# The experts' first bias: from a product on TensorE to a broadcast row added on VectorE

## The chip, the core and the metric

The kernel runs on one core of one Trainium2 chip. The metric is the device time of one execution in microseconds. Before the change the median of three runs is 451.1 us (449.95, 451.1 and 452.25). The profile is of one further execution, which took 448.92 us, of which 447.1 us are its span.

## What is computed

The kernel is three layers on x of shape 8 x 192 x 16 x 16 in float32: a convolutional attention, a performer attention and a mixture of experts. The change lies in the third. It has 2048 tokens of 192 channels; each token goes to 2 of 8 experts, and each expert is two matrices with biases and a GELU between them:

```python
for e in range(E):
    h = jax.nn.gelu(x_flat @ w1[e] + b1[e], approximate=False)   # w1[e] 192 x 768, b1[e] 768
    y = h @ w2[e] + b2[e]                                        # w2[e] 768 x 192, b2[e] 192
    out = out + combine[:, e:e + 1] * y
```

The kernel computes only the chosen experts: it gathers the tokens by expert and adds the weighted results back.

## The kernel before

**Stages.** The first layers and the choice of experts take the first 225 us. There `schedule()` writes out one order of steps that every engine's program goes through. Meanwhile GpSimd (POOL) cuts each expert's weights in a high and a low part, so that products of float32 accuracy can be made from several products on TensorE (PE); all of them lie in `w_all` by the time the experts start.

**The expert loop.** It has NT = 39 tiles of up to 128 gathered tokens of one expert (`expert_of[j]` names it; the engines that need it read it into a register). One tile goes through these steps:

- POOL gathers the tile's rows from DRAM into `z_in` (`gather`, line 679), up to four tiles ahead.
- PE transposes them into bank 0 (`slot_columns`, 1320), ScalarE (ACT) writes the high part `zs_hi` (`slot_rows`, 778), VectorE (DVE) the low part `zs_lo` (`slot_low`, 1046).
- PE makes the hidden layer (`hidden`, 1339 to 1344): two halves of 384 columns, each five products of the split parts and a sixth, line 1344, which adds the first bias: its stationary operand is a column of `expert_row` that is 1 for the rows of the expert in `b12_hl`, its moving operand is the split bias itself. The two halves of tiles j and j+1 lie in four banks.
- ACT takes GELU of each half out of its bank into `h_f` (`gelu`, 786).
- PE transposes `h_f` into banks 5 and 6 (`hidden_columns`, 1355), ACT writes the high part `h_hi` (`high_part`, 795), DVE the low part `h_lo` (`low_part`, 1054).
- PE makes the second product in bank 7 (`project`, 1367, 1368), with the second bias as a last product (1369). DVE adds up its two halves into `y_sb` (`result_rows`, 1062), and POOL scatters the rows to DRAM (`scatter`, 688).

**The order.** Each engine does its part in program order, staggered over the tiles. In iteration j PE does `slot_columns(j+2)`, `hidden(j+1)`, `hidden_columns(j)` and `project(j-1)`; ACT does `slot_rows(j+2)`, `gelu(j+1)` and `high_part(j)`; DVE does `slot_low(j+2)`, `low_part(j)` and `result_rows(j-1)`. POOL's program is one loop of gathers and scatters. SyncE (SP) issues the plain DMAs; in the expert loop it has none and waits at line 560 for the last scatters, after which it loads the scattered rows back (`y_back`, 563), and DVE adds them to the tokens, PE transposes, and SP stores.

**Before the loop.** SP loads both biases of all experts twice into `b12_raw` (522); POOL clears and splits `b12_hl` (579, 598 to 602), which holds up SP's first load of `w2` (544). `head_mask` is a tile of its own; it is used in the first layers, last in the step "kv" (925, 926). POOL's cut of expert 6 waits for that step (617).

Of the kernel before, what the change touches and what calls it, by code (L numbers as in the profile page):

```python
# [5 lines left out]
F32 = mybir.dt.float32  # L6
# [49 lines left out]
Y_RING = 3  # L56
ZC = 2 * P


# [110 lines left out]
def conv_attn_moe_kernel(nc, x_rows, x_tok, w_qkv0, wc_t, gamma, w_kqv, b_kq, b_v, w_feat, proj_t, proj_b, gate_w,  # L170
# [8 lines left out]
    with ExitStack() as ctx:  # L179
# [21 lines left out]
        ident = sb("ident", [P])  # L201
        head_mask = sb("head_mask", [HA, AUG])
        own_rows = sb("own_rows", [2])
# [13 lines left out]
        rank = sb("rank", [TT, E])  # L217
        b12_hl = sb("b12_hl", [F + C], F32R)
        numbers_sb = sb("numbers_sb", [P + 36])
# [54 lines left out]
        kp, at = place(at, "kp", [2 * VQ, C])  # L274
        kqv_raw, at = place(at, "kqv_raw", [2, 3 * C])
        assert at <= 7 * own
        z_tok, at = place(7 * own, "z_tok", [Z_RING, 2, C])
# [10 lines left out]
        w1_raw, at = place(8 * own, "w1_raw", [2, F])  # L288
        b12_raw, _ = place(at, "b12_raw", [F + C])
        w2_raw, after_raw = place(at, "w2_raw", [KT, C])  # L290
# [19 lines left out]
        zs_lo, at = place(at, "zs_lo", [2, 2 * P], F32R)  # L310
        z_in, at = place(at, "z_in", [G_RING, ZC])


# [28 lines left out]
        ld_w2 = sem("ld_w2")  # L342
        ld_b12 = sem("ld_b12")
        z_zero = sem("z_zero")
# [49 lines left out]
        w_split = sem("w_split")  # L394
        b12_split = sem("b12_split")
        mask_done = sem("mask_done")
# [7 lines left out]
        zs_hi_done = sem("zs_hi_done")  # L404
        zs_lo_done = sem("zs_lo_done")
        h_filled = sem("h_filled")
        gelu_done = sem("gelu_done")
# [79 lines left out]

        HALF = F // 2

        block = ctx.enter_context(nc.Block())  # L490
# [3 lines left out]
        def _(sp):  # L494
# [26 lines left out]
            for rows in (slice(0, E), slice(32, 32 + E)):  # L521
                sp.dma_start(b12_raw[rows], b12).then_inc(ld_b12, 16)
            sp.dma_start(numbers_sb[:], numbers).then_inc(ld_const2, 16)
# [15 lines left out]
            def load_w2(e):  # L539
                if e:  # L540
                    sp.wait_ge(w_split, PIECES * e)
                else:
                    sp.wait_ge(b12_split, 4)
                sp.dma_start(w2_raw[:], w2_k[e]).then_inc(ld_w2, 16)
# [3 lines left out]
            for step, i in order:  # L548
                if step == "load1":
                    load_w1(i)  # L550
                elif step == "load2":
                    load_w2(i)
                elif step == "zstore":
                    m = BATCH + i
                    sp.wait_ge(z_done, 2 * (m + 1))
                    rows = z_rows[1 + 2 * P * i:1 + 2 * P * (i + 1)].rearrange("(k p) c -> p k c", p=P)
                    sp.dma_start(rows[:, :, 0:C], z_tok[:, m % Z_RING]).then_inc(z_stored[m % Z_RING], 16)
                    sp.dma_start(rows[:, :, C:], z_tok[:, m % Z_RING, :, P:]).then_inc(z_stored[m % Z_RING], 16)
            for k in range(Y_RING):
                sp.wait_ge(scattered[k], 16 * len(range(k, NT, Y_RING)))  # L560
# [12 lines left out]
        def _(pool):  # L573
# [4 lines left out]
            nc.gpsimd.memset(minus_half[:], -0.5).then_inc(ones_done, 1)  # L578
            nc.gpsimd.memset(b12_hl[:].bitcast(F32), 0.0).then_inc(b12_split, 1)

# [13 lines left out]
            nc.gpsimd.memset(all_ones[:], 1.0).then_inc(mask_done, 1)  # L594
            pool.wait_ge(ld_b12, 32)
            pool.wait_ge(b12_split, 1)
            pool.wait_ge(mask_done, 2)
            nc.gpsimd.tensor_copy(b12_hl[0:E], b12_raw[0:E]).then_inc(b12_split, 1)
            pool.wait_ge(b12_split, 2)
            nc.gpsimd.tensor_copy(b12_hl[32:32 + E], b12_raw[32:32 + E]).then_inc(b12_split, 1)  # L600
            pool.wait_ge(b12_split, 3)
            nc.gpsimd.tensor_tensor(b12_hl[32:32 + E], b12_raw[32:32 + E], b12_hl[32:32 + E].bitcast(F32),
                                    ALU.subtract).then_inc(b12_split, 1)
            pool.wait_ge(b12_split, 4)

            def region_free(e):

                if e == 0:
                    pool.wait_ge(filled, JOB["qkv", HH // 4 - 1, 0] + 1)
                elif e <= 2:  # L610
                    pool.wait_ge(attn_filled, G)
                elif e == 3:
                    pool.wait_ge(filled, JOB["t0", BATCH - 1, 0] + 1)
                elif e <= 5:
                    pool.wait_ge(filled, JOB["qf", NCH - 1, 1] + 1)
                    pool.wait_ge(v_done, BATCH)
                elif e == 6:
                    pool.wait_ge(filled, JOB["kv", BATCH - 1, 0] + 1)
                else:
                    pool.wait_ge(filled, JOB["gate", BATCH - 1, 0] + 1)  # L620
                    for k in range(Z_RING):
                        pool.wait_ge(z_stored[k], 32 * len([m for m in range(BATCH, 2 * BATCH) if m % Z_RING == k]))
# [81 lines left out]
        def _(act):  # L704
            for step, i in order:
# [43 lines left out]
                elif step == "feat":  # L749
# [8 lines left out]
                    if i == 0:  # L758
                        act.wait_ge(b12_split, 4)
                    if i >= QQ:  # L760
# [19 lines left out]
            def gelu(j):  # L780

                for half in range(2):
                    act.wait_ge(h_filled, 2 * j + half + 1)
                    if j >= 2:
                        act.wait_ge(ht_filled, 2 * (j - 1))
                    nc.scalar.activation(h_f[:, j % 2, half * HALF:(half + 1) * HALF], hid_bank(j, half)[:, 0:HALF],  # L786
                                         ACT.Gelu).then_inc(gelu_done, 1)

# [25 lines left out]
        def _(dve):  # L814
# [228 lines left out]
            def slot_low(j):  # L1043
# [3 lines left out]
                                        ALU.subtract).then_inc(zs_lo_done, 1)  # L1047

            def low_part(j):

# [15 lines left out]
            for j in range(-1, NT + 1):  # L1066
                if j + 2 < NT:
                    slot_low(j + 2)
                if 0 <= j < NT:
                    low_part(j)  # L1070
# [15 lines left out]
        def _(pe):  # L1086
# [242 lines left out]
            def hidden(j, e):  # L1329
# [3 lines left out]
                for half in range(2):  # L1333
                    if j >= 2:
                        pe.wait_ge(gelu_done, 2 * (j - 2) + half + 1)
                    dst = hid_bank(j, half)[:, 0:HALF]
# [5 lines left out]
                    mm(dst, hi[:, P:], c, start=False, stop=False)  # L1342
                    mm(dst, lo[:, P:], c, start=False, stop=False)  # L1343
                    mm(dst, expert_row[:, j:j + 1].broadcast_to([P, P]), b12_hl[:, at:at + HALF],  # L1344
                       start=False, stop=True).then_inc(h_filled, 1)

# [11 lines left out]
            def project(j, e):  # L1358
# [4 lines left out]
                for f in range(KT):  # L1363
# [4 lines left out]
                    mm(dst[:, 0:C], h_lo[:, j % 2, f], both[:, 0:C], start=False, stop=False)  # L1368
                mm(dst[:, 0:C], expert_row[:, j:j + 1].broadcast_to([P, P]), b12_hl[:, F:], start=False,  # L1369
                   stop=True).then_inc(y_filled, 1)  # L1370

            pe.wait_ge(w_split, PIECES * E)
            pe.wait_ge(b12_split, 4)
            pe.wait_ge(expert_done, 2)
# [98 lines left out]
```

## Time and profile before

| | us |
|---|---|
| median of the runs (three) | 451.1 |
| profiled execution | 448.92 |
| its span | 447.1 |
| PE, PEld, DVE, ACT, POOL busy in the span | 386.5, 326.2, 221.1, 146.5, 183.6 |
| expert loop, first to last transpose of gathered rows (lines 1320), and its last scatter | 229.0 to 406.6; 424.10 |
| mean granted TensorE clock, share of full speed | 0.857 |

PE is TensorE at products and transposes, PEld its loads of the stationary operand, which lie beside the products. A row of the timeline is start, duration, engine, line, operation, out<-in, shapes and count, and in square brackets how long the engine stood idle before it and what ended that. Products on PE overlap: the time that one takes in a row of them is the distance of two starts, not its duration. A row of a group is line, engine, operation, out<-in, shapes and count, then busy us and mean ns, then the idle time before. "q" after an engine's name is its instruction queue.

### The profile page before, as it was taken

The numbers are of one execution on the slowest core, as the hardware profiler recorded it, in microseconds if no ns is written. First come the engines' busy times: TensorE is split into PE (matmuls) and PEld (weight loads), VectorE is DVE, ScalarE is ACT, GpSimd is POOL, SyncE is SP. The second block draws the span as 40 slices with busy tenths as digits, with TensorE's granted clock in tenths as the row PEclk, the third lists the DMA queues.
The fourth block names the chain that finished last, engine by engine and source line by source line (L and its number), as shares of the span: only waits on it lengthen the run. The fifth ranks groups of instructions, "written<-read, shape, count | busy, mean of one in ns | idle before, by whom it ended". The sixth has DMA issues, their size and how long they took to land.

```text
span 447.1 us, 6970 instructions
## 1 busy us (share of the span) xinstructions
PE 386.5 (86%) x2255; PEld 326.2 (73%) x2255; DVE 221.1 (49%) x503; ACT 146.5 (33%) x321; POOL 183.6 (41%) x185
## 2 busy tenths in 40 slices
PE   7989989899999999620549999999999999999625
PEld 4755454687786677520539999999999999999513
DVE  0054466596451387969743344344344344343335
ACT  1135531324422222100024444444434434443113
POOL 1294005159820378889052434434434434412200
PEclk8555988689999999855558999999999999999955
DMA  6934000002410056560020111111111111210076
GB/s 161 246 124 125 1 1 1 0 1 82 125 43 0 8 164 165 152 165 31 0 72 23 52 54 43 51 54 44 51 54 41 51 54 43 51 29 20 28 234 198
DMA packets 26587, 31.79 MB, mean 71 GB/s; under 512 B 6161, under 2 KB 21594, under 8 KB 26554
## 3 DMA queue, kind: packets, MB, share of 16 engines
q1 hardware_dynamic: 22810, 22.39, 17.6%
q0 software_dynamic: 3744, 8.95, 6.7%
q8 instruction: 21, 0.34, 0.3%
q14 instruction: 12, 0.10, 0.1%
HBM read 23.83 MB, written 7.50 MB: 70 GB/s over the span
## 4 chain that ended last, share of the span: by engine, by line
PE 45%; DVE 8%; DMA 3%; issue 1%; POOL 0%; ACT 0%; SPq 0%; ACTq 0%; DVEq 0%; POOLq 0%
PE bank L1367 10%; PE bank L1355 6%; PE bank L1368 5%; PE bank L1339 3%; PE bank L1343 3%; PE bank L1342 3%; PE bank L1344 3%; PE bank L1341 3%; PE bank L1340 3%; PE bank L1320 2%; DVE t_tok L1080 2%; PE bank L1310 2%; DMA y_back<-y_rows 2%; DMA y_rows<-y_sb,to_row 1%; PE bank L1369 1%
## 5 line engine op out<-in xcount | busy, mean ns | idle before, releaser
L688 POOL DMA_INDIRECT y_rows<-y_sb,to_row x39 | 38.5, 986 | 106.1 <-DVE y_sb L1062 102.9
L1054 DVE TENSOR_TENSOR h_lo<-bank,h_hi 128x384 fp32r<-128x384 f32 x78 | 39.9, 553 | 82.3 <-ACT h_hi L795 82.3
L1367 PE MATMUL bank<-w_all,h_hi 128*128 x234 | 71.8, 369 | 0.8 <-DVE y_sb L1062 0.7
L1368 PE MATMUL bank<-w_all,h_lo 128*128 x234 | 58.6, 250 | 0.0
L786 ACT ACTIVATE h_f<-bank 128x384 f32<-128x384 f32 x78 | 38.4, 492 | 50.8 <-PE bank L1344 50.8
L679 POOL DMA_INDIRECT z_in<-z_rows,from_row x39 | 37.9, 973 | 30.9 <-DVE from_row L1022 14.2
L1367 PEld LDWEIGHTS bank<-w_all,h_hi 128*128 128x128 f32 x234 | 44.0, 188 | 1.2 <-issue 1.2
L1368 PEld LDWEIGHTS bank<-w_all,h_lo 128*128 128x128 f32 x234 | 44.7, 191 | 0.0
L778 ACT CAST zs_hi<-bank 128x256 fp32r<-128x256 f32 x39 | 14.6, 375 | 84.9 <-PE bank L1320 84.9
L662 POOL TENSOR_SCALAR var_eps<-mean_var 128x2 f32<-128x2 f32 x16 | 3.9, 246 | 75.8 <-DVE mean_var L880 75.8
L795 ACT CAST h_hi<-bank 128x384 fp32r<-128x384 f32 x78 | 33.4, 486 | 1.5 <-PE bank L1355 1.5
L1062 DVE TENSOR_REDUCE y_sb<-bank 128x192 f32<-128x384 f32 x39 | 21.8, 558 | 23.2 <-PE bank L1369 23.2
L1355 PE MATMUL bank<-ident,h_f 128*128 128x128 f32 x234 | 31.9, 272 | 0.0
L1339 PE MATMUL bank<-w_all,zs_hi 128*128 x78 | 30.2, 388 | 0.5 <-issue 0.5
L1355 PEld LDWEIGHTS bank<-ident,h_f 128*128 128x128 f32 x234 | 27.9, 140 | 1.2
L1344 PE MATMUL bank<-b_hl,expert_row 128*128 128x384 f32 x78 | 26.7, 342 | 0.0
L1340 PE MATMUL bank<-w_all,zs_lo 128*128 x78 | 26.7, 342 | 0.0
L1342 PE MATMUL bank<-w_all,zs_hi 128*128 x78 | 26.6, 341 | 0.0
L1341 PE MATMUL bank<-w_all,zs_hi 128*128 x78 | 26.6, 341 | 0.0
L1343 PE MATMUL bank<-w_all,zs_lo 128*128 x78 | 26.6, 341 | 0.0
L1046 DVE TENSOR_TENSOR zs_lo<-bank,zs_hi 128x256 fp32r<-128x256 f32 x39 | 16.6, 425 | 9.3 <-ACT zs_hi L778 6.9
L649 POOL TENSOR_TENSOR w_all<-w_raw,w_all 128x1152 fp32r<-128x1152 f32 x8 | 21.0, 2620 | 0.4
(201 smaller groups left out, 849.8 us busy)
## 6 DMA issues: line engine op xcount, KB each, us to landing
w_raw<-in_w_dram SPq DMA_DIRECT2D x8, 576.0 KB, 4.2
w_raw<-in_w_dram SPq DMA_DIRECT2D x8, 384.0 KB, 3.5
w_raw<-in_w_dram SPq DMA_DIRECT2D x16, 192.0 KB, 3.9
y_back<-y_rows SPq DMA_DIRECT2D x8, 384.0 KB, 7.7
t_tok<-in_x_tok_dram SPq DMA_DIRECT2D x1, 1536.0 KB, 8.0
z_rows<-z_tok SPq DMA_DIRECT2D x8, 192.0 KB, 2.6
xa<-in_x_rows_dram SPq DMA_DIRECT2D x4, 256.0 KB, 4.3
out_dram<-out_a SPq DMA_DIRECT2D x8, 128.0 KB, 2.0
```

What stands on the lines that cost most here:

```text
L688: nc.gpsimd.indirect_dma_start(out=y_rows, out_offset=bass.IndirectOffsetOnAxis(ap=to_row[:, j:j + 1], axis=0), in_=y_sb[:, j % Y_RING], i ...
L786: nc.scalar.activation(h_f[:, j % 2, half * HALF:(half + 1) * HALF], hid_bank(j, half)[:, 0:HALF], ACT.Gelu).then_inc(gelu_done, 1)
L1054: nc.vector.tensor_tensor(h_lo[:, j % 2, three], bank[5 + half][:, 0:HALF].rearrange("p (k t) -> p k t", k=3), h_hi[:, j % 2, three].bitca ...
L1339: mm(dst, hi[:, 0:P], a, start=True, stop=False)
L1340: mm(dst, lo[:, 0:P], a, start=False, stop=False)
L1341: mm(dst, hi[:, 0:P], b, start=False, stop=False)
L1342: mm(dst, hi[:, P:], c, start=False, stop=False)
L1343: mm(dst, lo[:, P:], c, start=False, stop=False)
L1344: mm(dst, expert_row[:, j:j + 1].broadcast_to([P, P]), b12_hl[:, at:at + HALF], start=False, stop=True).then_inc(h_filled, 1)
L1355: ins = nc.tensor.transpose(bank[5 + half][:, k * P:(k + 1) * P], h_f[:, j % 2, f * P:(f + 1) * P], ident[:])
L1367: mm(dst, h_hi[:, j % 2, f], both, start=(f == 0), stop=False)
L1368: mm(dst[:, 0:C], h_lo[:, j % 2, f], both[:, 0:C], start=False, stop=False)
```

## The change

The sixth product of each half is gone, and `b12_hl` shrinks to the second bias, `b2_hl`. In the loop SP reads `expert_of[j]` and loads the bias of each half, 384 numbers of one row of DRAM, to all 128 partitions, into a ring `b_in` of three; load n waits until the sum of load n-3 is done. DVE adds it to the half's bank and writes `h_f` (`add_bias(j+1)`, between `slot_low(j+2)` and `low_part(j)`), and ACT takes GELU of `h_f` in place. A bank is free for the tile after next when the sum has been taken, no longer when GELU has. `head_mask` moves into the region that expert 6's weights take later, so that cut waits for the "kv" step's last operation on DVE.

```diff
+HALF = F // 2
+B_RING = 3
-        head_mask = sb("head_mask", [HA, AUG])
-        b12_hl = sb("b12_hl", [F + C], F32R)
+        b2_hl = sb("b2_hl", [C], F32R)
+        head_mask, at = place(at, "head_mask", [HA, AUG])
+        b_in, at = place(at, "b_in", [B_RING, HALF])
...
-                sp.dma_start(b12_raw[rows], b12).then_inc(ld_b12, 16)
+                sp.dma_start(b2_raw[rows], b12[:, F:]).then_inc(ld_b2, 16)
...
+            sp.wait_ge(expert_done, 1)
+            for j in range(NT):
+                e = sp.value_load(expert_of[0:1, j:j + 1], min_val=0, max_val=E - 1)
+                for half in range(2):
+                    n = 2 * j + half
+                    if n >= B_RING:
+                        sp.wait_ge(h_sum, n - B_RING + 1)
+                    bias = b12[bass.ds(e, 1), half * HALF:(half + 1) * HALF]
+                    sp.dma_start(b_in[:, n % B_RING], bias.broadcast_to([P, HALF])).then_inc(ld_b1[n % B_RING], 16)
             for k in range(Y_RING):
                 sp.wait_ge(scattered[k], 16 * len(range(k, NT, Y_RING)))
...
                 elif e == 6:
-                    pool.wait_ge(filled, JOB["kv", BATCH - 1, 0] + 1)
+                    pool.wait_ge(kv_done, 2 * BATCH)
...
             def gelu(j):
                 for half in range(2):
-                    act.wait_ge(h_filled, 2 * j + half + 1)
-                    if j >= 2:
-                        act.wait_ge(ht_filled, 2 * (j - 1))
-                    nc.scalar.activation(h_f[:, j % 2, half * HALF:(half + 1) * HALF], hid_bank(j, half)[:, 0:HALF],
-                                         ACT.Gelu).then_inc(gelu_done, 1)
+                    act.wait_ge(h_sum, 2 * j + half + 1)
+                    h = h_f[:, j % 2, half * HALF:(half + 1) * HALF]
+                    nc.scalar.activation(h, h, ACT.Gelu).then_inc(gelu_done, 1)
...
+            def add_bias(j):
+                for half in range(2):
+                    n = 2 * j + half
+                    dve.wait_ge(h_filled, n + 1)
+                    dve.wait_ge(ld_b1[n % B_RING], 16 * (n // B_RING + 1))
+                    if j >= 2:
+                        dve.wait_ge(ht_filled, 2 * (j - 1))
+                    nc.vector.tensor_tensor(h_f[:, j % 2, half * HALF:(half + 1) * HALF], hid_bank(j, half)[:, 0:HALF],
+                                            b_in[:, n % B_RING], ALU.add).then_inc(h_sum, 1)
...
                 if j + 2 < NT:
                     slot_low(j + 2)
+                if j + 1 < NT:
+                    add_bias(j + 1)
                 if 0 <= j < NT:
                     low_part(j)
...
                     if j >= 2:
-                        pe.wait_ge(gelu_done, 2 * (j - 2) + half + 1)
+                        pe.wait_ge(h_sum, 2 * (j - 2) + half + 1)
...
-                    mm(dst, lo[:, P:], c, start=False, stop=False)
-                    mm(dst, expert_row[:, j:j + 1].broadcast_to([P, P]), b12_hl[:, at:at + HALF],
-                       start=False, stop=True).then_inc(h_filled, 1)
+                    mm(dst, lo[:, P:], c, start=False, stop=True).then_inc(h_filled, 1)
```

## Rows read from the trace of the kernel before

**Rows 1.** The page: busy time by engine; the last chain, by line.
```profile
PE 386.5 (86%) x2255; PEld 326.2 (73%) x2255; DVE 221.1 (49%) x503; ACT 146.5 (33%) x321; POOL 183.6 (41%) x185
PE bank L1367 10%; PE bank L1355 6%; PE bank L1368 5%; PE bank L1339 3%; PE bank L1343 3%; PE bank L1342 3%; PE bank L1344 3%; PE bank L1341 3%; PE bank L1340 3%; PE bank L1320 2%; DVE t_tok L1080 2%; PE bank L1310 2%; DMA y_back<-y_rows 2%; DMA y_rows<-y_sb,to_row 1%; PE bank L1369 1%
```
**Rows 2.** Windows: length, each engine's busy us (instructions), clock, DMA share, GB/s.
```profile
230.00:240.00 10.00, 8.75 (x39) 8.24 (x40) 1.43 (x4) 4.58 (x10) 3.69 (x4) 0.65 0.24 67
253.86:258.63 4.77, 4.77 (x36) 4.74 (x34) 2.00 (x4) 2.11 (x5) 1.97 (x2) 1.00 0.16 48
```
**Rows 3.** The chain of waits inside one tile: start, us, what.
```profile
292.31 0.18 PE bank L1339
...
294.23 0.17 PE bank L1344
294.40 0.66 PE bank L1355 x6
```
**Rows 4.** The timeline of one tile: ACT, DVE, PE's last bias product.
```profile
302.30 0.42 DVE L1046 TENSOR_TENSOR zs_lo<-bank,zs_hi 128x256 fp32r<-128x256 f32 x1
302.94 0.49 ACT L786 ACTIVATE h_f<-bank 128x384 f32<-128x384 f32 x1 [0.67 <-PE bank L1344]
303.61 0.34 PE L1344 MATMUL bank<-b_hl,expert_row 128*128 128x384 f32 x1
303.99 0.49 ACT L786 ACTIVATE h_f<-bank 128x384 f32<-128x384 f32 x1 [0.55 <-PE bank L1344]
304.38 0.86 ACT L795 CAST h_hi<-bank 128x384 fp32r<-128x384 f32 x2
304.88 1.02 DVE L1054 TENSOR_TENSOR h_lo<-bank,h_hi 128x384 fp32r<-128x384 f32 x2 [2.16 <-ACT h_hi L795]
306.45 0.56 DVE L1062 TENSOR_REDUCE y_sb<-bank 128x192 f32<-128x384 f32 x1 [0.54 <-PE bank L1369]
```
**Rows 5.** Groups by line and shape, whole span: DVE, then ACT.
```profile
L1054 DVE TENSOR_TENSOR h_lo<-bank,h_hi 128x384 fp32r<-128x384 f32 x78 | 39.9, 553 | 82.3 <-ACT h_hi L795 82.3
L910 DVE TENSOR_SCALAR kq<-bank,b_kq_sb 128x512 f32<-128x512 f32 x8 | 5.9, 750 | 5.2 <-ACT kq L747 5.2
L778 ACT CAST zs_hi<-bank 128x256 fp32r<-128x256 f32 x39 | 14.6, 375 | 84.9 <-PE bank L1320 84.9
L771 ACT ACTIVATE gates<-logits 128x128 f32<-128x128 f32 x1 | 0.3, 310 | 5.5 <-DVE logits L964 5.5
```
**Rows 6.** DMA issues: transfer, queue, count, KB each, median us from issue to landing.
```profile
w_raw<-in_w_dram SPq DMA_DIRECT2D x16, 192.0 KB, 3.9
y_back<-y_rows SPq DMA_DIRECT2D x8, 384.0 KB, 7.7
z_rows<-z_tok SPq DMA_DIRECT2D x8, 192.0 KB, 2.6
b_v_sb<-in_b_v_dram SPq DMA_DIRECT2D x1, 96.0 KB, 3.0
```
**Rows 7.** SP's issue of a broadcast; reads of `expert_of` (min/median/max ns).
```profile
17.53 0.43 SPq L517 DMA_DIRECT2D b_v_sb<-in_b_v_dram  x1
L1324 PEldq TENSOR_LOAD <-expert_of x39: 295/303/498, 230.8 to 408.9; - x39
```
**Rows 8.** The timeline where the clock rises in the loop.
```profile
236.66 0.51 PE L1340 MATMUL bank<-w_all,zs_lo 128*128 x1
236.98 0.36 PE L1341 MATMUL bank<-w_all,zs_hi 128*128 x1
```
**Rows 9.** SP's waits; POOL's cut of expert 6; the "kv" step on DVE.
```profile
SPq L544 <- POOL b_hl L602: 3.0, 1, 3.0
189.44 0.82 POOL L632 CAST w_all<-w_raw 128x768 fp32r<-128x768 f32 x1 [0.98 <-DMA w_raw<-in_w_dram]
L925 DVE TENSOR_TENSOR kv_a<-bank,head_mask x8: 267/300/300, 107.8 to 152.6; 128x136 f32<-128x136 f32 x8
```
**Rows 10.** The timeline after the last tile's first product.
```profile
419.55 0.43 PE L1367 MATMUL bank<-w_all,h_hi 128*128 x1 [0.73 <-DVE y_sb L1062]
```

More of the change, by code:

```diff
@@ L288, in conv_attn_moe_kernel @@
         w1_raw, at = place(8 * own, "w1_raw", [2, F])
-        b12_raw, _ = place(at, "b12_raw", [F + C])
+        b2_raw, _ = place(at, "b2_raw", [C])
         w2_raw, after_raw = place(at, "w2_raw", [KT, C])
@@ L342, in conv_attn_moe_kernel @@
         ld_w2 = sem("ld_w2")
-        ld_b12 = sem("ld_b12")
+        ld_b2 = sem("ld_b2")
         z_zero = sem("z_zero")
@@ L394, in conv_attn_moe_kernel @@
         w_split = sem("w_split")
-        b12_split = sem("b12_split")
+        b2_split = sem("b2_split")
         mask_done = sem("mask_done")
@@ L405, in conv_attn_moe_kernel @@
         zs_lo_done = sem("zs_lo_done")
+        ld_b1 = [sem(f"ld_b1_{k}") for k in range(B_RING)]
+        h_sum = sem("h_sum")
         h_filled = sem("h_filled")
@@ L486, in hid_bank @@
             return bank[1 + 2 * (j % 2) + half]
-        HALF = F // 2
         block = ctx.enter_context(nc.Block())
@@ L542, in load_w2 @@
                 else:
-                    sp.wait_ge(b12_split, 4)
+                    sp.wait_ge(b2_split, 4)
                 sp.dma_start(w2_raw[:], w2_k[e]).then_inc(ld_w2, 16)
@@ L578, in _ @@
             nc.gpsimd.memset(minus_half[:], -0.5).then_inc(ones_done, 1)
-            nc.gpsimd.memset(b12_hl[:].bitcast(F32), 0.0).then_inc(b12_split, 1)
+            nc.gpsimd.memset(b2_hl[:].bitcast(F32), 0.0).then_inc(b2_split, 1)
             pool.wait_ge(ld_kqv, 16 * 3)
@@ L594, in _ @@
             nc.gpsimd.memset(all_ones[:], 1.0).then_inc(mask_done, 1)
-            pool.wait_ge(ld_b12, 32)
-            pool.wait_ge(b12_split, 1)
+            pool.wait_ge(ld_b2, 32)
+            pool.wait_ge(b2_split, 1)
             pool.wait_ge(mask_done, 2)
[L598 to L604, printed above, removed]
+            nc.gpsimd.tensor_copy(b2_hl[0:E], b2_raw[0:E]).then_inc(b2_split, 1)
+            pool.wait_ge(b2_split, 2)
+            nc.gpsimd.tensor_copy(b2_hl[32:32 + E], b2_raw[32:32 + E]).then_inc(b2_split, 1)
+            pool.wait_ge(b2_split, 3)
+            nc.gpsimd.tensor_tensor(b2_hl[32:32 + E], b2_raw[32:32 + E], b2_hl[32:32 + E].bitcast(F32),
+                                    ALU.subtract).then_inc(b2_split, 1)
+            pool.wait_ge(b2_split, 4)
             def region_free(e):
@@ L758, in _ @@
                     if i == 0:
-                        act.wait_ge(b12_split, 4)
+                        act.wait_ge(b2_split, 4)
                     if i >= QQ:
@@ L1368, in project @@
                     mm(dst[:, 0:C], h_lo[:, j % 2, f], both[:, 0:C], start=False, stop=False)
-                mm(dst[:, 0:C], expert_row[:, j:j + 1].broadcast_to([P, P]), b12_hl[:, F:], start=False,
+                mm(dst[:, 0:C], expert_row[:, j:j + 1].broadcast_to([P, P]), b2_hl[:], start=False,
                    stop=True).then_inc(y_filled, 1)
             pe.wait_ge(w_split, PIECES * E)
-            pe.wait_ge(b12_split, 4)
+            pe.wait_ge(b2_split, 4)
             pe.wait_ge(expert_done, 2)
```

## The prediction

> **What bounds the kernel now.** I read the page's first section, then its chain, then windows of the expert loop, then one tile in the chain of waits and in the timeline. In the first the reader is to see that TensorE is busy for 386.5 us of 447.1 and no other engine for more than 221.1 [rows 1]. That is a mean over stages, so the chain comes next: its largest parts are all lines of the expert loop, and line 1344, the product that the change removes, holds 3% by itself [rows 1], some 13 us. Whether this is worth 13 us depends on whether anything else is close behind PE in that stage. The window of one tile says no: a tile takes 4.77 us, PE is busy for all of them at the full granted clock (1.00, which is 2.4 GHz), DVE for 2.00, ACT for 2.11, POOL for 1.97, the DMA engines for a share of 0.16 [rows 2]. Inside the tile the chain runs from one product to the next with no gap: twelve hidden products stand between 292.31 and 294.40, so each costs 2.09 / 12 = 0.174 us [rows 3]. Their durations in the timeline (0.34 [rows 4]) overlap and are not the price.
>
> **PE, removed.** 39 tiles with two bias products each make 78 x 0.174 = 13.6 us. In the first two tiles the clock is lower: at 236.66 a product starts 0.32 us before the next one, at 236.98 the clock rises [rows 8], and the window around has a mean of 0.65 [rows 2]. If the clock rises at the same moment after, work moved ahead of it is still done at half speed, and each product is worth its price at full speed. If it rises after the same work, three products are worth 0.32 instead of 0.174, 0.4 us more. I take 13.6 and keep 14.0 as the far end. The Trainium skill (TensorE: Matmul & The Clock Gate, "Back-to-back issue gap") has N / 2.4 + 2.5 ns for a product of N columns, 162.5 ns for 384; by it, as an estimate, the 78 would be worth 12.7 us. The trace's distance is 174 ns, and it decides.
>
> **DVE, added.** Two additions of 128x384 in each tile, one operand in a PSUM bank, one in SBUF. The nearest row is line 1054, the same shape and the same places: 0.553 us alone [rows 5], 1.02 for two in a row [rows 4]. From below it cannot be free; from above, line 910's 0.750 for 512 columns [rows 5] is more than it can need. I take 1.02 a tile, since 1054 differs only in its operation. DVE's 2.00 become 3.0 of a new period of 4.77 - 0.35 = 4.42. So it is not the bound by load; what counts is its order.
>
> **The wait that is added.** In DVE's program the additions stand ahead of `low_part(j)` and `result_rows(j-1)`, and GELU now waits for them. While `add_bias(j+1)` waits, the low parts that `project(j)` needs and the sum that frees bank 7 wait behind it. This makes a loop through two engines, whose length I add up from rows: `slot_low` 0.42, two additions 1.02, second GELU 0.49, 0.50 from the start of `high_part` to `low_part` (304.38 to 304.88), two low parts 1.02, `result_rows` 0.56 [rows 4]. That is 4.01; a hop from DVE to ACT, about the 0.04 that lie between the end of the product at 303.95 and GELU at 303.99 [rows 4], and 0.05 more for GELU (below) make 4.10. The first `high_part` starts 0.1 before GELU has ended (304.38 against 303.99 + 0.49), so 3.9 to 4.2 holds it. PE needs 4.42: the loop has some 0.3 us to spare and costs nothing; if that cover goes, each 0.1 above 4.42 costs 3.9 us. The bank that is now freed by the addition and `h_f`'s own wait, moved from ACT to DVE, both ask for work of two tiles before, done long since; 0.
>
> On PE's side the new delay is one addition, 0.59 with the hop, before the last GELU. The second half's products end about 303.6 in the old tile's time (303.95 less two products); the addition, GELU, high and low parts then end near 306.2, and the products and transposes that need them stand in the next iteration, near 307.9 (303.44 plus one new period). 1.7 us are left.
>
> GELU reads SBUF in place of PSUM. From SBUF the nearest row is line 771, 310 ns for 128 columns; from PSUM 256 columns cost 375 [rows 5] and 384 cost 490 [rows 4], so a column about 0.9 ns. That puts 384 columns from SBUF at 310 + 256 x 0.9 = 540: 0.05 us more, and I take that. Columns at no cost (310) and at the whole of 771's price (930) are the ends, -0.18 and +0.44; the upper one would take the loop to 4.5.
>
> **SP, DMA, added.** 78 loads of 192 KB. SP has nothing else to do until line 560. Its issue costs 0.43 us for a broadcast like it, and a read of `expert_of` 0.30 on PE's queue [rows 7]; about 1.2 us of SP a tile. Landing: 2.6 us for 192 KB to DRAM, 3.0 for a 96 KB broadcast, 3.9 for 192 KB loads that go out three at once; 7.7 for 384 KB loads sent eight in a row [rows 6]. I take 3.3, between the two single transfers and the crowded one, and keep 2.6 and 7.7 as ends. The tight slot is the second half: its buffer is freed by the first addition of the tile before, which ends 0.55 after its start, and it is needed one period and 0.88 after that start (0.88 is five products), at 5.3. That leaves 5.3 - 0.55 - 0.1 - 0.43 = 4.2 us for the landing, or 4.6 if landing counts from the start of the issue. 3.3 fits, with about 1 us over. The load is 393 KB more a tile beside about 230 (48 GB/s for 4.77 us), so by bytes the share of the DMA engines goes from 0.16 to 0.43. Gathers are four tiles ahead. At the loop's start the first three loads go out beside the first gathers and could hold back one of them once, by no more than about the issue of one load (0.43 [rows 7]) and by nothing if they pass each other; I take 0.2.
>
> **Ahead of the loop and behind it.** SP waited 3.0 us for the split of `b12_hl` [rows 9]; a fifth of the columns shortens that, but expert 0's cut is not on the chain, so 0. `head_mask` in expert 6's region: the last "kv" product is at 152.6, that expert's cut at 189.44 after a DMA [rows 9], 37 us later; 0. Behind the last hidden layer PE waits for `y_sb` [rows 10]: unchanged, and so are the stores.
>
> **Sum.** 448.92 - 13.6 + 0.2 = 435.5 for an execution like the profiled one. The three runs have a median of 451.1, 2.2 above it; the same gain from there is 437.7. I predict runs, and take 437.6.
>
> **Rivals.**
> First, DVE's loop becomes the bound. For it: seven steps in order through two engines, only 0.3 us of room. Against: no step of it is unmeasured but the addition and GELU's source. With each addition at its upper end, 0.75 and no overlap, it is 4.10 + 1.50 - 1.02 = 4.58; the gain is 39 x 0.19 = 7.4, the time 443.7. GELU at its upper end comes to about the same.
>
> Second, on the other side: the biases come late. Its place is `add_bias`'s wait for the load; behind it queue the low parts and `result_rows`, and PE stops. Per two tiles the cycle is: first addition, hops, issue and landing (0.55 + 0.1 + 0.43 + L), then from that tile's second addition to the next tile's first, 4.10 - 0.5 = 3.6. A tile takes (4.68 + L) / 2: PE's 4.42 at L = 4.2, the old 4.77 at L = 4.9, and from there the kernel is slower. At 6.0, inside the bounds, it is 5.34, so 39 x 0.57 = 22 us more, 473, before any lower clock on a PE that stops; at 7.7 it would be 506. For it: 7.7 and 3.9 in crowded moments. Against: two loads in flight are no crowd.
>
> Third, the change does less than it says because of the loop's start: the additions also pass through the low-clock tiles with GELU's table load and the first gathers, and PE stops for 1 to 3 us before the steady state. 440. Against: PE goes from product to product there without a gap [rows 8], and DVE is busy for 1.43 of 10 us [rows 2].
>
> **Chances and range.** Forecast 0.80, first rival 0.08, second 0.08, third 0.04. The forecast's own range is 434.5 to 440 (14.0 at one end, spread of the runs at the other). I give 434 to 444.5, which takes in the first and third and leaves out the second, though its costs are within the bounds of a landing. A measurement of this kernel tells about 0.5%, 2.3 us, from no change. Faster: the forecast, nearly all of the first and third and little of the second, 0.87; within: 0.06; slower: 0.07.
>
> **What would show it.** Tiles of 4.42 us with PE busy for all of them at clock 1.00, and ten hidden products between L1339 and the transposes. Additions near 0.55 us, DVE 3.0 busy a tile. The loop's slack: DVE still idle for about 0.3 us or more before the first addition or `result_rows`, released by PE. Landings under 4.2 us, and no wait of DVE for `b_in`. It is wrong if PE shows idle time in the loop released by `h_lo`, `h_f` or `y_sb`, if DVE's waits name the bias load, or if the products that stay grow longer.

## The result

The changed kernel takes 433.26 us in the median of four runs (428.12, 431.74, 434.79, 435.26), beside 451.4 us of the kernel before in the same comparison (four runs, 449.95 to 452.25): ratio 0.953, interval 0.945 to 0.961. This ratio and those below are of fast runs alone (of the changed kernel here 428.12 and 431.74; a run over 1.5% above its kernel's fastest counts as slow), while the medians are of all runs, and here theirs is 0.960. The forecast was 437.6 with a range of 434.0 to 444.5. The direction is right, but the gain is 18.1 us instead of 13.8, and the time lies 0.7 us below the range. The profiled execution took 434.79 us with a span of 433.0, close to the 435.5 that the sum gave for it.

The page of the changed kernel, busy time by engine and the last chain by line (before: [rows 1]):

```profile
PE 375.2 (87%) x2177; PEld 312.3 (72%) x2177; DVE 259.6 (60%) x581; ACT 148.9 (34%) x321; POOL 179.9 (42%) x185
...
PE bank L1388 10%; PE bank L1376 6%; PE bank L1389 5%; PE bank L1362 3%; PE bank L1364 3%; PE bank L1363 3%; PE bank L1365 3%; PE bank L1366 3%; PE bank L1343 2%; DVE t_tok L1103 2%; PE bank L1333 2%; DMA y_back<-y_rows 1%; DMA y_rows<-y_sb,to_row 1%; PE bank L1390 1%; DMA z_in<-z_rows,from_row 1%
```

PE is 11.3 us less busy, DVE 38.5 us more, and the chain still runs over PE's lines, with one line less in the hidden layer: 1362 to 1366, then the transposes at 1376. Neither the added sum (1067) nor the load of the bias stands among its lines.

Windows of the changed kernel, columns as in [rows 2], the last one a single tile:

```profile
300.00:340.00 40.00, 40.00 (x282) 39.71 (x281) 27.33 (x55) 19.76 (x46) 17.71 (x19) 1.00 0.56 142
340.00:380.00 40.00, 40.00 (x283) 39.72 (x282) 27.54 (x55) 19.76 (x46) 17.63 (x18) 1.00 0.60 140
300.01:304.43 4.42, 4.42 (x32) 4.39 (x31) 3.04 (x6) 2.17 (x6) 1.96 (x3) 1.00 0.51 143
```

A tile takes 4.42 us instead of 4.77, at the same clock of 1.00, and DVE has 3.04 of them instead of 2.00. The timeline of that tile, DVE's rows and then ACT's (before: [rows 4]):

```profile
300.21 0.56 DVE L1067 TENSOR_TENSOR h_f<-bank,b_in 128x384 f32<-128x384 f32 x1 [0.31 <-PE bank L1366]
301.73 1.02 DVE L1075 TENSOR_TENSOR h_lo<-bank,h_hi 128x384 fp32r<-128x384 f32 x2 [0.96 <-ACT h_hi L805]
302.67 0.56 DVE L1083 TENSOR_REDUCE y_sb<-bank 128x192 f32<-128x384 f32 x1
303.29 0.42 DVE L1056 TENSOR_TENSOR zs_lo<-bank,zs_hi 128x256 fp32r<-128x256 f32 x1
303.76 0.56 DVE L1067 TENSOR_TENSOR h_f<-bank,b_in 128x384 f32<-128x384 f32 x1
```
```profile
299.94 0.53 ACT L797 ACTIVATE h_f<-h_f 128x384 f32<-128x384 f32 x1 [1.10 <-DVE h_f L1067]
300.80 0.52 ACT L797 ACTIVATE h_f<-h_f 128x384 f32<-128x384 f32 x1 [0.34 <-DVE h_f L1067]
301.23 0.84 ACT L805 CAST h_hi<-bank 128x384 fp32r<-128x384 f32 x2
```

The bracket in the first row decides between the forecast and its first rival: ahead of the second addition DVE has time over and waits 0.31 us for PE's last hidden product. If DVE's loop were the bound, no row of it would wait for PE. The page's groups (before: [rows 5]) and its DMA issues (KB each, median us to landing; before: [rows 6]):

```profile
L797 ACT ACTIVATE h_f<-h_f 128x384 f32<-128x384 f32 x78 | 41.0, 526 | 58.0 <-DVE h_f L1067 58.0
...
L1067 DVE TENSOR_TENSOR h_f<-bank,b_in 128x384 f32<-128x384 f32 x78 | 43.4, 557 | 15.9 <-PE bank L1366 14.2
```
```profile
b_in<-in_b_dram SPq DMA_DIRECT2D x78, 192.0 KB, 3.5
...
y_back<-y_rows SPq DMA_DIRECT2D x8, 384.0 KB, 6.1
```

**Where the time went.** A run of this kernel has three stretches, divided by two moments of PE: the start of the first hidden product and the start of the last second-bias product (1369 before, 1390 after). Each is read from the first and last start of a line's instructions. Here they are for the kernel before in its second profile (before_again, below):

```profile
L1339 PE MATMUL bank<-w_all,zs_hi x78: 334/390/684, 227.8 to 408.5; 128*128 x78
L1369 PE MATMUL bank<-b_hl,expert_row x39: 270/279/280, 240.2 to 417.5; 128*128 128x192 f32 x39
```

The loop goes from 227.8 to 417.5, 189.7 us. The same lines of the changed kernel in its third profile (after_third):

```profile
L1362 PE MATMUL bank<-w_all,zs_hi x78: 334/391/681, 230.8 to 397.4; 128*128 x78
L1390 PE MATMUL bank<-b_hl,expert_row x39: 271/277/278, 241.6 to 406.2; 128*128 128x192 f32 x39
```

From 230.8 to 406.2 it is 175.4 us. All profiles read in this way, in us:

| kernel | loop starts | loop | from its end to the span's end |
|---|---|---|---|
| before | 231.9 | 189.4 | 25.8 |
| before_again | 227.8 | 189.7 | 24.2 |
| after | 233.8 | 175.6 | 23.6 |
| after_again | 231.2 | 175.4 | 23.9 |
| after_third | 230.8 | 175.4 | 24.1 |
| drop_only | 237.3 | 176.0 | 25.4 |
| pre_only | 233.2 | 190.3 | 25.1 |
| late_split | 230.8 | 175.7 | 24.0 |
| dummy_loads | 232.2 | 190.0 | 24.9 |
| dummy_half | 235.0 | 190.1 | 25.1 |
| ring2 | 230.5 | 184.5 | 25.0 |
| extra1 | 233.9 | 176.1 | 25.4 |
| extra2 | 230.5 | 185.5 | 25.0 |
| both_rows (to its last product) | 230.7 | 182.1 | 26.6 |

Between the two profiled executions the loop gave 13.8 us, the start took 1.9 back and the end gave 2.2: 14.1, which is 448.92 less 434.79. The loop is the same within 0.3 us for one kernel; the two other columns are not. So two questions were left for experiments: does each part of the change do in the loop what the sum says, and are the differences outside it the change's or the execution's?

### The profile page after: what moved, and what is told of

Read it like the earlier page. It is cut to its first block, busy times and chain, and to the rows that moved or that the text cites. A ratio compares the mean times of both kernels' runs of the same rounds, so it can differ in the third digit from the quotient of the medians.

```text
span 433.0 us, 7249 instructions
## 1 busy us (share of the span) xinstructions
PE 375.2 (87%) x2177; PEld 312.3 (72%) x2177; DVE 259.6 (60%) x581; ACT 148.9 (34%) x321; POOL 179.9 (42%) x185
## 4 chain that ended last, share of the span: by engine, by line
PE 43%; DVE 8%; DMA 3%; issue 1%; POOL 0%; ACT 0%; SPq 0%; ACTq 0%; DVEq 0%; POOLq 0%
PE bank L1388 10%; PE bank L1376 6%; PE bank L1389 5%; PE bank L1362 3%; PE bank L1364 3%; PE bank L1363 3%; PE bank L1365 3%; PE bank L1366 3%; PE bank L1343 2%; DVE t_tok L1103 2%; PE bank L1333 2%; DMA y_back<-y_rows 1%; DMA y_rows<-y_sb,to_row 1%; PE bank L1390 1%; DMA z_in<-z_rows,from_row 1%
## 5 line engine op out<-in xcount | busy, mean ns | idle before, releaser
L797 ACT ACTIVATE h_f<-h_f 128x384 f32<-128x384 f32 x78 | 41.0, 526 | 58.0 <-DVE h_f L1067 58.0
L1067 DVE TENSOR_TENSOR h_f<-bank,b_in 128x384 f32<-128x384 f32 x78 | 43.4, 557 | 15.9 <-PE bank L1366 14.2
L1365 PE MATMUL bank<-w_all,zs_hi 128*128 x78 | 26.6, 341 | 0.0
L858 DVE TENSOR_REDUCE neg_max<-bank 128x1 f32<-128x384 f32 x24 | 12.2, 552 | 19.4 <-PE bank L1157 19.4
```

What stands on the lines that cost most here:

```text
L797: nc.scalar.activation(h, h, ACT.Gelu).then_inc(gelu_done, 1)
L1067: nc.vector.tensor_tensor(h_f[:, j % 2, half * HALF:(half + 1) * HALF], hid_bank(j, half)[:, 0:HALF], b_in[:, n % B_RING], ALU.add).then_i ...
```

## The experiments

**The products alone, the work ahead alone.** drop_only is the kernel before without the 78 products and with nothing in their place, so the first bias is missing from its result; pre_only has the smaller split of the biases, the moved mask and the other wait of expert 6, but all the products, with weights standing in for the bias; late_split is the changed kernel with the old, wide split ahead of the loop (the moved mask and the wait of expert 6 stay).

```diff
drop_only, from the kernel before
-                    mm(dst, lo[:, P:], c, start=False, stop=False)
-                    mm(dst, expert_row[:, j:j + 1].broadcast_to([P, P]), b12_hl[:, at:at + HALF],
-                       start=False, stop=True).then_inc(h_filled, 1)
+                    mm(dst, lo[:, P:], c, start=False, stop=True).then_inc(h_filled, 1)
pre_only, from the kernel before
-                sp.dma_start(b12_raw[rows], b12).then_inc(ld_b12, 16)
+                sp.dma_start(b2_raw[rows], b12[:, F:]).then_inc(ld_b12, 16)
...
-                    pool.wait_ge(filled, JOB["kv", BATCH - 1, 0] + 1)
+                    pool.wait_ge(kv_done, 2 * BATCH)
...
-                    mm(dst, expert_row[:, j:j + 1].broadcast_to([P, P]), b12_hl[:, at:at + HALF],
+                    mm(dst, expert_row[:, j:j + 1].broadcast_to([P, P]), weights(e, at, HALF),
late_split, from the changed kernel
-                sp.dma_start(b2_raw[rows], b12[:, F:]).then_inc(ld_b2, 16)
+                sp.dma_start(b2_raw[rows], b12).then_inc(ld_b2, 16)
...
-            nc.gpsimd.memset(b2_hl[:].bitcast(F32), 0.0).then_inc(b2_split, 1)
+            nc.gpsimd.memset(b12_hl[:].bitcast(F32), 0.0).then_inc(b2_split, 1)
```

> The changed kernel itself, once more, for more executions and a second profile. Theory 1 (the loop): first hidden product to last second-bias product takes 175.6 us again, 13.8 less than before; what its executions have beyond that (428 to 435 us) is a spread ahead of the loop and behind it that the change did not make, so it shows as other times of the same stages. Theory 2 (the shorter split ahead of the loop): the same loop, and the stages ahead of the loop are 3 to 5 us shorter than before in most executions. Both: a median of 430 to 435.

> The kernel before without the 78 bias products, and nothing else: GELU still reads the bank, no loads, no additions, the stages ahead of the loop as before (the first bias is left out of the result). Theory 1: the loop takes the same 175.6 us as in the changed kernel, within 0.5, since the additions are hidden, and the median is that of the changed kernel, within 2 us. Theory 2: the loop is the same, and the median is 451.4 - 13.7 = 437.7, 4 to 5 above the changed kernel.

> The kernel before with only what the change does ahead of the loop: the second bias alone is loaded and split, head_mask lies in expert 6's region. The loop keeps its 78 products, with weights as a stand-in for the bias (so the first bias is wrong in the result). Theory 1: no difference to before, 449.5 to 452. Theory 2: 446 to 448.

> The changed kernel with the work ahead of the loop as it was before: both biases loaded, cleared and split at full width in a scratch tile (and one small copy more). Theory 1: as the changed kernel, 430 to 435. Theory 2: 4 to 5 us above it, 437 to 438.

Beside a median before of 449.85: after_again 433.06 (0.960, 0.954 to 0.966), drop_only 435.69 (0.960, 0.953 to 0.966), late_split 434.02 (0.967, 0.963 to 0.971), pre_only 448.11 (0.997, 0.993 to 1.000). Taking the products out, without any addition, load or wait, shortens the loop to 176.0; the whole change has 175.4 to 175.6. So everything that the change adds inside the loop costs nothing that can be seen. The work ahead of it is worth 1.7 us by pre_only, with an interval that reaches to none, and late_split, with the old split, has a median 1.0 above after_again's; the 4 to 5 us of late_split's second theory did not come. drop_only's median lies between its two expectations and decides neither. A window of drop_only's loop shows how little of the room DVE needed there (columns as above):

```profile
300.00:340.00 40.00, 40.00 (x282) 39.71 (x281) 18.04 (x36) 19.04 (x47) 17.72 (x19) 1.00 0.18 54
```

PE is at 40.00 of 40 as in the changed kernel, DVE at 18.04 instead of 27.33, the DMA share 0.18 instead of 0.56: the same loop with and without the load on the other two.

**The loads alone.** dummy_loads is pre_only with the 78 broadcasts that nobody reads; dummy_half stops them after 20 tiles. They were meant to tell whether the loads shorten the end: in the six profiles so far the last scatter began 1.7 us after the last product where the biases were loaded, 2.2 to 2.8 where not.

```diff
dummy_loads, from pre_only
+            sp.wait_ge(expert_done, 1)
+            for j in range(NT):
...
+                        sp.wait_ge(gelu_done, n - B_RING + 1)
...
+                    sp.dma_start(b_in[:, n % B_RING], bias.broadcast_to([P, HALF])).then_inc(ld_b1[n % B_RING], 16)
dummy_half, from dummy_loads
-            for j in range(NT):
+            for j in range(20):
```

> pre_only (the loop with all 78 products, GELU from the bank) with the 78 bias loads added on SP, paced by GELU in place of the additions; nobody reads them (the first bias is left out of the result). It asks what the loads do by themselves, in the loop and behind it. In the loop both theories expect nothing: 4.77 us a tile, about 190 from the first hidden product to the last second-bias product, since PE is the bound and no one waits. Theory A for the stage behind the loop: the loads make the tail shorter, so it takes 23.6 to 24.0 us from the last second-bias product to the end, as in the three kernels with loads, and the last scatter starts 1.7 us after that product. Theory B: the shorter tail came by the other parts of the change or by chance, so it takes 25.1 to 25.8 as in the three kernels without loads, and the scatter starts 2.2 to 2.8 after.

> dummy_loads with the loads of the first 20 tiles alone, so that for the last 90 us of the loop SP issues nothing, as before the change. Theory A1, the DMA path of SP must have been in use shortly before: the tail is 25.1 to 25.8 us again. Theory A2, anything that the loads leave behind for good is enough: 23.6 to 24.0.

dummy_loads took 448.86 (0.997, 0.989 to 1.006) beside 448.88, dummy_half 452.01 in its only run. The loads cost the old loop nothing (190.0, 190.1), and they don't shorten the end (24.9, 25.1; the last scatter 2.9 us behind the last product in dummy_loads).

**Late biases on purpose.** ring2 has two buffers instead of three, so a load starts one addition later.

```diff
-B_RING = 3
+B_RING = 2
```

> The changed kernel with two buffers for the bias in place of three. Each load then waits for the addition of the tile before, so its cycle is one addition, hops, issue and landing: 0.55 + 0.1 + 0.43 + 3.45 = 4.5 us a tile if landing counts from the end of the issue, 4.1 if from its start. By the prediction's formula the tile is the larger of this and PE's 4.42: 4.42 to 4.5, the loop 175.6 to 179, and DVE's waits name the load in the first case. Rival: the landing has no room at all beyond what it used, and the tile goes to 4.8 or more, the loop beyond 189, as before the change.

Its loop took 184.5 us, 8.9 more, the run 441.77: more than the 179 that was expected at most, less than the rival's 189. The waits of its loop (us in all, times, longest):

```profile
DVE h_f L1067 <- issue: 21.0, 29, 1.5
...
DVE h_f L1067 <- DMA b_in<-in_b_dram: 3.4, 8, 0.9
```

Those rows are not in the first profile of the changed kernel; from 245 to 395 us DVE waits there ahead of line 1067 for PE alone (10.3 us, 33 times, none over 0.3). Its second and third profiles have one wait for `b_in` each, of 0.5 and 0.2 us, and the same loop. So the second rival was a real mechanism: with a buffer less it takes 9 of the 14 us back. With three it stays away, since the landings are 3.0 to 4.9 us with a median of 3.5, and 4.2 was the prediction's limit for a steady loop. "issue" stands where the profile shows no releaser; that it is the load follows from the edit, which changed nothing else, and from the landings: in the trace of ring2 most additions start 0.08 us after their load has landed (one load lands at 302.18, its addition starts at 302.26).

**How much room DVE's loop has.** extra1 has one maximum over 384 columns per tile on DVE that nobody reads, extra2 has two, ahead of the first low part (the expectation of extra2 calls them sums).

```diff
+                    for k in range(1 if half == 0 else 0):
+                        nc.vector.tensor_reduce(spare[:, k:k + 1], bank[5][:, 0:HALF], AX.X, ALU.max)
extra2: range(2 if half == 0 else 0)
```

> The changed kernel with one operation more on DVE in each tile: a maximum over 384 columns of a PSUM bank, 0.55 us alone, some 0.48 in a row, ahead of the first low part, written where nobody reads. If the loop through DVE and ACT is 4.10 us long, as the prediction added it up, it becomes 4.6, and that is the new tile: the loop takes 175.6 + 38 x 0.18 = 182 to 183. Rival 1, the loop has much more room than that (DVE is busy for 3.0 of 4.42 only): nothing changes, 175.6. Rival 2, it had none left: 4.9, 194.

> The changed kernel with two sums over 384 columns per tile on VectorE that nobody reads, ahead of the first low part. With one of them the tile stayed at 4.42 us and 0.15 us of waiting for TensorE were left before the second addition. Theory (the loop through VectorE and ScalarE is about 3.8 us without them): 3.8 + 0.94 = 4.74 us, so the loop takes 187 to 189 us and VectorE no longer waits for TensorE before the second addition. Rival (there is more room than that wait shows, the loop is 3.5 or less): tile 4.42 to 4.45, loop 176 to 177 us.

extra1 took 437.21 with a loop of 176.1: its expectation missed, the room was larger. extra2 took 442.84 with a loop of 185.5, below the 187 to 189 that were expected, but with the tile bound as expected. Its DVE in one tile:

```profile
302.64 1.02 DVE L1077 TENSOR_REDUCE spare<-bank 128x1 f32<-128x384 f32 x2 [0.96 <-ACT h_hi L806]
303.58 1.01 DVE L1078 TENSOR_TENSOR h_lo<-bank,h_hi 128x384 fp32r<-128x384 f32 x2
304.51 0.55 DVE L1086 TENSOR_REDUCE y_sb<-bank 128x192 f32<-128x384 f32 x1
304.97 0.41 DVE L1057 TENSOR_TENSOR zs_lo<-bank,zs_hi 128x256 fp32r<-128x256 f32 x1
305.30 1.01 DVE L1068 TENSOR_TENSOR h_f<-bank,b_in 128x384 f32<-128x384 f32 x2
307.27 1.02 DVE L1077 TENSOR_REDUCE spare<-bank 128x1 f32<-128x384 f32 x2 [0.96 <-ACT h_hi L806]
```

This is what the first rival looks like: no wait for PE in any row, the next tile 4.63 us later. Without the two maxima (302.64 to 303.58, 0.94) the loop is 3.69 us. The prediction had 4.10. The rows show where the rest went: back to back, each operation starts 0.08 to 0.09 before the listed end of the one ahead of it, so the stretch from 302.64 to 305.30 is 2.66 us where the durations add up to 2.99. And from the first addition to the release by `h_hi` it is 1.97, where 2.10 had been added up (1.02 + 0.04 + 0.54 + 0.50). The page's chain of extra2 names the load of `b_in` for 16% of the span, as what released `result_rows` (1086). That line does not read `b_in`, and DVE has no wait for `b_in` in the whole run, so the load is not what bounds it.

PE, by the way, counts as busy in all of it. A window of extra2:

```profile
300.00:310.00 10.00, 10.00 (x69) 9.45 (x68) 8.08 (x19) 4.02 (x10) 3.92 (x4) 1.00 0.52 135
```

10.00 of 10, though a tile takes 4.63 and not 4.42. Most of the 0.2 us lies ahead of the first product of the second layer (1391), which starts 0.20 us after the start of the last transpose; in the changed kernel it is 0.03. The load of its stationary operand waits there:

```profile
PEld bank L1391 <- issue: 4.9, 30, 0.2
```

The row names no releaser; in program order what that product waits for last is `result_rows`, which frees bank 7 and ends at 305.06 above, 0.13 us before that load starts. The distance of two tiles, PEld's waits and the other engines' brackets tell a waiting PE here, PE's busy time doesn't.

**The second bias the same way.** If PE alone sets the loop, the second bias product is worth taking out too. both_rows loads it into the tile's place in `y_sb`, and DVE makes two additions instead of one sum.

```diff
+            def load_second(j):
+                if j >= Y_RING:
+                    sp.wait_ge(scattered[j % Y_RING], 16 * (j // Y_RING))
+                bias = b12[bass.ds(tile_expert[j], 1), F:F + C]
+                sp.dma_start(y_sb[:, j % Y_RING], bias.broadcast_to([P, C])).then_inc(ld_y2[j % Y_RING], 16)
...
+                nc.vector.tensor_tensor(y, bank[7][:, 0:C], y, ALU.add).then_inc(y_half, 1)
+                dve.wait_ge(y_half, j + 1)
+                nc.vector.tensor_tensor(y, bank[7][:, C:2 * C], y, ALU.add).then_inc(y_out, 1)
```

> The second bias goes the same way: its 39 products of 192 columns are gone from TensorE (in the changed kernel such a product starts 0.12 us before what follows it), SyncE broadcasts the row of the tile's expert into the tile's place in y_sb, and VectorE makes two additions of 192 columns instead of one sum over two halves. Theory (TensorE alone sets the loop, VectorE's loop is about 3.8 us long and takes some 0.15 us more): tile 4.30 us, from the first hidden product to the last product of the loop 171 us against 175.6, time some 4.5 us under the changed kernel's. Rival (the loop through VectorE and ScalarE is as long as the 4.10 us that the prediction added up, plus 0.3): the tile stays at 4.4 and nothing is won. Second rival: a third transfer per tile makes the first bias late; VectorE then waits for b_in and the tile is 4.5 or more.

It took 443.69 us in the median of six, 9 more than after_third beside it; five runs lie from 441.41 to 446.93, but one took 434.44, as long as after_third. The profile is of the 441.41, and what follows is shown for that execution alone. Up to 350 us its tile is 4.33, near the 4.30 of the theory; then it is not. Two windows, and POOL's and SP's rows in the second:

```profile
330.00:340.00 10.00, 10.00 (x73) 9.91 (x72) 6.92 (x16) 4.68 (x11) 4.02 (x5) 1.00 0.56 153
...
370.00:380.00 10.00, 9.24 (x62) 8.61 (x61) 6.19 (x14) 3.68 (x10) 3.51 (x4) 1.00 0.59 140
```
```profile
373.36 0.99 POOL L715 DMA_INDIRECT y_rows<-y_sb,to_row  x1 [2.74 <-DMA y_rows<-y_sb,to_row]
...
379.06 0.99 POOL L715 DMA_INDIRECT y_rows<-y_sb,to_row  x1 [3.44 <-DMA y_rows<-y_sb,to_row]
```
```profile
378.44 0.33 SPq L571 DMA_DIRECT2D y_sb<-in_b_dram  x1
379.53 0.85 SPq L581 DMA_DIRECT2D b_in<-in_b_dram  x2
```

Each scatter waits for the one before to land, and that now takes longer than a tile: 5.70 us between these two, 4.5 to 5.1 between most others there, and 4.6 on average already from the first scatter to 350 us, where the lag has used up the three places of `y_sb`. The load into `y_sb` waits for a scatter to land, too (it starts 0.62 us before the next scatter, at 378.44 and 379.06), and the loads of `b_in` stand behind it in SP's program: at 378.12, 378.86 and 382.75 DVE stands still ahead of its additions. So the second rival came true in this execution, not by slower loads (`b_in` lands in 3.4 in the median) but, as these rows are read here, by the scatters' chain and by the place of the new load in SP's order. No run changed that order alone, so what each of the two costs is not shown. A version that beats both kernels was not found.

**What lies outside the loop.** The kernel before and the changed kernel, profiled once more:

> The kernel before once more, for the spread of what lies outside the loop. Theory (only the loop differs by the change; the start varies from execution to execution): loop 189.4 us within 1, first hidden product anywhere from 230.5 to 237.5, the end 25 to 26 us after the last product of the loop. Rival (the change shortens the start as well): the first hidden product at 232 or later each time.

> The changed kernel a third time. Theory: loop 175.5 us within 0.5, first hidden product anywhere from 230.5 to 237.5, time 430 to 436 with single runs from 427 to 438; the end 23.5 to 25.5 us after the loop's last product. Rival (the stores and the last loads are faster by the change): the end at 24.0 or less again.

before_again took 443.55, 5.4 us less than the profiled execution of the same kernel, with the same loop: it started 4.1 us earlier and ended 1.6 us faster. after_third has 434.63 in the median of six (ratio 0.967, 0.962 to 0.973 to a median before of 449.3), its profiled execution 432.13. One of the eleven runs behind that 449.3 took 632.12 us at a mean granted clock of 0.542, near the lower of the two levels (1.2 GHz); the other ten lie between 443.99 and 451.9. Here is a stretch ahead of the loop, first in the profile of before, then in before_again:

```profile
60.00:225.00 165.00, 132.08 (x723) 98.86 (x721) 109.33 (x262) 35.27 (x60) 87.42 (x82) 0.83 0.23 64
```
```profile
60.00:225.00 165.00, 128.12 (x749) 96.86 (x745) 116.01 (x279) 38.29 (x68) 90.08 (x85) 0.87 0.23 64
```

The program is the same; the mean granted clock (of stretches at 1.2 and at 2.4 GHz) is 0.83 in one and 0.87 in the other, and PE does more (749 products listed against 723) in less busy time. That is where an execution gets early or late. What makes the clock differ, no run here shows. The rival on the start fell with this, as far as it said 232 or later for the kernel before: the earliest loop of all the profiles (227.8) is that kernel's.

The end took 23.6, 23.9, 24.1 and 24.0 us in the three profiles of the changed kernel and in late_split, but 25.0 to 25.4 in ring2, extra1 and extra2, whose end is the same program, and 24.2 to 25.8 with the old loop (drop_only among them). Two things make it up. One goes with how long `y_back` takes: from the start of the last scatter to the end it is 21.9 to 22.4 us where its median landing is 6.1 to 6.7 (the changed kernel's three, late_split, before_again, dummy_loads) and 22.6 to 23.7 where it is 7.2 to 7.8 (before, drop_only, pre_only, dummy_half, ring2, extra1, extra2). Both occur with either loop, so this part is the execution's. The other is the last scatter, which waits for the one ahead of it to land; before, and in the changed kernel:

```profile
424.10 0.97 POOL L688 DMA_INDIRECT y_rows<-y_sb,to_row  x1 [3.16 <-DMA y_rows<-y_sb,to_row]
...
411.12 0.96 POOL L700 DMA_INDIRECT y_rows<-y_sb,to_row  x1 [2.11 <-DMA y_rows<-y_sb,to_row]
```

It starts 1.7 to 1.8 us after the last product in all seven profiles with one broadcast per half and the additions (after, after_again, after_third, late_split, ring2, extra1, extra2; both_rows, whose scatters lag, stands apart) and 2.2 to 2.9 after it in the six with GELU out of the bank (before, before_again, drop_only, pre_only, dummy_loads, dummy_half). So 0.4 to 1.2 us of the end go with the changed loop, and by dummy_loads not with the loads. Why, no run here shows.

## Why the prediction missed

- **PE, removed: right.** 13.6 from 0.174 a product; the loop gave 13.8 with the change and 13.4 in drop_only. The Trainium skill's formula (TensorE: Matmul & The Clock Gate, "Back-to-back issue gap"), by which the prediction had 12.7 as an estimate, stands there for a single product by itself and not for a stream of them; this stream's gain lies 0.7 to 1.1 us above it.
- **DVE, added: right.** 557 ns an addition, where 553 was taken; 3.04 a tile, where 3.0 was.
- **GELU in place: right.** 526 ns from SBUF, where 540 was estimated, and 490 from the bank.
- **The added wait: right in its verdict, 0.4 off in its size.** The loop is 3.69, outside of the 3.9 to 4.2 that was to hold it, because durations of operations in a row were added up that overlap. Since PE needs 4.42 the error cost nothing, but it would have called a kernel with 0.5 us more on DVE a loss (extra1 was expected to take 182 to 183 us in the loop), and extra1 took 176.1. That the wait seen, 0.31, looks like the 0.3 of room that was forecast is luck: the room is 0.73 (4.42 - 3.69), and the wait came ahead of the second addition, not of the first one or `result_rows`.
- **The loads: right in time, low in share.** Landing 3.5 where 3.3 was taken, and hardly a wait for `b_in` (none, one of 0.5 and one of 0.2 us in three profiles). The DMA share went to 0.51 to 0.60, not 0.43: bytes went from some 50 to 140 GB/s, 2.8 times, the share from 0.16 to 0.56, 3.5 times. Scaling by bytes was too kind to these transfers, which write one row to 128 partitions.
- **The start of the loop: 0.2 for nothing.** The loop of 175.4 to 175.6 leaves no room for it: 189.4 less 13.6 is 175.8.
- **Ahead and behind: the step that failed.** The step is "the three runs have a median of 451.1, 2.2 above it; the same gain from there is 437.7". It carried the distance between one profiled execution and three runs over to the changed kernel as if it belonged to the program. It belonged to the executions: the profile of after lies 1.5 above the median of its runs, not 2.2 below, and the kernel before has medians of 449.85, 448.88 and 449.3 in the three later comparisons, with single runs down to 442. By the 435.5 that the sum gave for an execution, the profiled one was 0.7 off. The range, too, left out the spread on its low side: its end there came from the larger price of the products (14.0), and 434.0 lies 14.9 below the profiled 448.92, the earliest execution known then, which leaves 0.9 for an earlier one. One kernel's runs lie 8 us apart (428.0 to 436.35 for the changed one). With 6 us below the forecast and not 3.6, the range would have held the time. Of the 4.3 us between forecast and result, 2.2 are this step and 0.2 the start's allowance; some 2 are left.
- **The stores, put at "unchanged": up to 1.2 off.** The last scatter starts 0.4 to 1.2 us sooner behind the last product with the changed loop.
- **What stays open.** Over the loop's 13.8 us the comparisons show gains of 18.1, 16.8 and 14.7 in the medians. Of the rest, 0.4 to 1.2 go with the last scatter, and up to 1.7 can be the smaller split ahead of the loop (pre_only), which does not stand clear of the spread. So the cause of the gain beyond the loop stays open in part; its 18.1 has the highest median before of all.

## What to carry to other kernels

An engine that is busy throughout a stage gives back every operation that is taken from it, at the distance of two starts, as long as the longest loop through the other engines stays shorter than its new period; measure that loop by loading it until it becomes the bound, since durations added up came out 0.4 us too long here. A broadcast load per tile is hidden if its buffer comes free early enough, one buffer less cost 9 of 14 us here, and a load that waits for something slow had better not stand ahead of one that is due in the same queue (argued from both_rows, not shown by a run of its own). Before a range is given, look at how far executions of the unchanged kernel lie apart, stage by stage: three runs tell too little of it, and the difference between a profile and their median is no property of the kernel.

## What the runs showed of the hardware

- Two operations of 0.55 us on VectorE, one behind the other, take 0.94 from the first start to the start of what follows, not 1.1; each next one starts 0.08 to 0.09 before the listed end (extra2).
- PE reads as busy for 10.00 of 10 us while each tile waits 0.2 us for another engine; PEld does not (9.45 of 10, and a wait row) (extra2).
- 78 broadcasts of one 1.5 KB row to 128 partitions raise the DMA share by 0.4, the median landing of the gathers from 2.8 to 3.7 and more, and that of the scatters from 2.3 to 2.4 in two profiles of the changed kernel and to 3.6 in the third, at no cost to the loop. With a third broadcast per tile it is 3.8, and there the scatters' own chain became longer than a tile.
- The same program had a mean granted clock of 0.83 and 0.87 over 165 us ahead of its loop in two executions, 4 us at the loop's start.
